# A decoder layer's expert FFN: the output projection of a chunk in one piece, in two banks

## The chip, the cores and the metric

The kernel runs on one core of a Trainium2 chip. The metric is the device time of one execution in microseconds (us); the kernel before takes 1669.93 us, the median of 3 runs (1666.84 to 1672.39). A core has a matrix engine (TensorE, PE in the profile, with its weight loads as PEld), VectorE (DVE), ScalarE (ACT), GpSimd (POOL) and SyncE (SP), which here only issues DMAs. Each engine works through its own queue in order; semaphores tie them together.

## The reference

The input x is 16 sequences of 256 tokens of width 256. Three residual stages follow each other, each on a layer-normed x:

```python
x = x + self_attention(layernorm(x))          # 16 heads of 16
x = x + cross_attention(ctx, layernorm(x))    # 8 heads of 64
x = x + ffn(layernorm(x))
```

The change lies in the FFN, a mixture of 16 experts over 8 slices ("heads") of 32 columns of each token:

```python
h = x @ Wm + bm
t = h.reshape(tokens * 8, 32)
w = softmax(t @ expert_emb)                    # 16 experts
topw, topi = top_k(w, 2)
hmid = gelu(einsum('td,edi->tei', t, W1) + b1) # every expert, 128 wide
eo = einsum('tei,eio->teo', hmid, W2) + b2
comb = sum of the two chosen eo, weighted by topw
out = comb.reshape(tokens, 256) @ Wo + bo
```

All is computed in float32 precision (the up projection as float16 pieces).

## The kernel before, in words

The FFN takes the 4096 tokens in 8 chunks of 512 (`CHUNKS`). A chunk has 32 groups (`GROUPS`): 8 heads times 4 groups of 4 experts. In the step of group n, TensorE's loop (`body` at L2255) makes the up projections of that group's four experts, in two pairs (`up`, L2196), and between them the two halves of the down projection of groups n-2 and n-1 (`down`, L2212). An up pair fills one of two double banks `ps_u`; ScalarE turns it into `act_out` by one GELU of 1024 columns (`gelu`, L2102), two per group; the next pair into the same banks waits for that GELU. The down projection goes into one of two banks `ps_e`; VectorE's `gate` (L2001) adds the bias, multiplies by the gate of the token and writes `pr`; GpSimd adds the four groups of a head (`add_groups`). TensorE's `combine(c, q)` folds four heads' sums into the bank `ps_y` (q=0 in step 26 of the chunk itself, q=1 in step 6 of the next), and VectorE copies them to `comb` (`evacuate_comb`).

The output projection of a chunk (`project_out`, L2243) is eight pieces: n (token half), t and k, each a 128x128 by 128x256 float32 product that the profile shows as two matmul records. They run in the next chunk's loop, at the ends of the steps in `OUT_STEPS` (L1783): the four pieces of n=0 in step 8, and those of n=1 in steps 11 and 12. Both halves are written into `ps_y`, so n=1 waits until VectorE has read n=0 (`finish(c-1, 0, 0)`, after gate 7). VectorE's `finish(c, n, part)` (L2017) adds the bias in part 0 (reading the bank) and x in part 1; the other three run after gates 23, 24 and 25 in the order (0,1), (1,0), (1,1). Until (1,0) has read `ps_y`, `combine(c, 0)` of step 26 waits.

Interleaved with this is the routing of the next chunks. It all goes through one bank, `ps_f`: transposes of the normed tokens for chunk c+2 (steps 27, 28), `project_h` (steps 30, 31 and, of chunk c+1, 1, 2), the logits of chunk c+1 (steps 4, 5), which VectorE reads after gates 4 and 6 (`less_maximum`, the second read ends with `less_max`), then nothing until `transpose_gates(c + 1)` in step 25. ScalarE's exponentials of the routing (`exponentials`, L2089) sit behind the GELUs of group 8; they need another activation table, so a table load stands ahead of them and another ahead of the next GELU. The rest of the routing is VectorE work after gates 8 to 22, by `ROUTE_STEPS`. The last chunk has no routing of a next one; its loop has steps 8, 11, 12 and 26 as the others. The order of each engine's work is written out by hand in the loops.

Of the kernel before, what the change touches and what calls it, by code (L numbers as in the profile page):

```python
# [36 lines left out]
CHUNKS = B * S // CH  # L37
# [1649 lines left out]
def ffn(nc, X, ident, x_raw, w1, h_parts, gates_t, Wm, bm, expert_emb, rank, W2, b2, Wo, bo, fold_in, out):  # L1687
# [9 lines left out]
    with Env(nc, "p3") as env:  # L1697
# [39 lines left out]
        ps_f = env.psum("f")  # L1737
        ps_u = [env.psum(f"u{i}", 2) for i in range(2)]
        ps_e = [env.psum(f"e{i}") for i in range(2)]
        ps_y = env.psum("y")  # L1740
# [12 lines left out]
        less_max = env.sem("less_max", 1, 1)  # L1753
# [3 lines left out]
        gT_ready = env.sem("gT_ready", 1, 1)  # L1757
# [16 lines left out]
        y_part = env.sem("y_part", 1)  # L1774
# [5 lines left out]
        TOP = 17  # L1780


        OUT_STEPS = (8, 8, 8, 8, 11, 11, 12, 12)  # L1783
        ROUTE_STEPS = (4, 6, 8, 9, *range(10, 21), 21, 22)
        ROUTE_FIRST = (11, 12, 14, 14, 15, 15, 16, 16, 17, 17, 18, 18, 19, 19, 20, 21, 22)

# [124 lines left out]
        def _(dve):  # L1911
# [10 lines left out]
            def normalise(c, tiles):  # L1922
                if c > 1:
                    dve.wait_ge(xnT_ps.sem, xnT_ps.at(2 * c))
                for t in tiles:
                    nc.vector.tensor_scalar(xn[:, t, :], X[:, bass.ds(CT_ * c + t, 1), :].rearrange("p a d -> p (a d)"),
                                            mv[:, bass.ds(CT_ * c + t, 1), 0:1].rearrange("p a d -> p (a d)"),
                                            rstd[:, bass.ds(CT_ * c + t, 1)],
                                            ALU.subtract, ALU.mult).then_inc(xn_ready.sem, 1)
# [60 lines left out]
            def route(c, s):  # L1990

                if s < 2:
                    less_maximum(c, s)
                elif s < 4:
                    softmax(c, s - 2)
                elif s < 15:
                    choose(c, (s - 4) // 6, (s - 4) % 6)
                else:
                    make_gates(c, s - 15)

            def gate(c, n):  # L2001

                h, g = divmod(n, G4)
                dve.wait_ge(e_ps.sem, e_ps.at(GROUPS * c + n + 1))
                if g == 0:

                    dve.wait_ge(gb_loaded[(HF * c + h) % 3].sem, 64 * ((HF * c + h) // 3 + 1))
                    dve.wait_ge(sum_ready.sem, sum_ready.at(8 * c + h - 1))
                nc.vector.scalar_tensor_tensor(pr[:, h % 2, g, :], ps_e[n % 2][:], b2c[:, g:g + 1], gb[:, (HF * c + h) % 3, g, :],  # L2009
                                               ALU.add, ALU.mult).then_inc(pr_ready.sem, 1)  # L2010

            def evacuate_comb(c, q):
                dve.wait_ge(c_ps.sem, c_ps.at(2 * c + q + 1))
                dve.wait_ge(y_ps.sem, y_ps.at(2 * c))
                nc.vector.tensor_copy(comb[:, q, :], ps_y[:]).then_inc(comb_ready.sem, 1)

            def finish(c, n, part):  # L2017

                if part == 0:
                    dve.wait_ge(y_ps.sem, y_ps.at(2 * c + n + 1))  # L2020
                    dve.wait_ge(y_stored[n].sem, y_stored[n].at(16 * c))
                    bank = ps_f if c == CHUNKS - 1 and n == 1 else ps_y
                    nc.vector.tensor_tensor(y[:, n, :, :], bank[:].rearrange("p (t d) -> p t d", t=2), bob[:], ALU.add  # L2023
                                            ).then_inc(y_part.sem, 1)
                else:
                    dve.wait_ge(y_part.sem, y_part.at(2 * c + n + 1))
                    nc.vector.tensor_tensor(y[:, n, :, :], y[:, n, :, :], X[:, bass.ds(CT_ * c + 2 * n, 2), :], ALU.add
                                            ).then_inc(y_ready.sem, 1)

            def body(c):  # L2030

                before, more = c > 0, c + 1 < CHUNKS
                steps = ROUTE_FIRST if c == 0 else ROUTE_STEPS
                for n in range(GROUPS):
                    gate(c, n)
                    if c + 2 < CHUNKS:
                        if c > 0 and n < CT_:
                            normalise(c + 2, (n,))
                        if c == 0 and n in (22, 23):
                            normalise(c + 2, (2 * n - 44, 2 * n - 43))  # L2040
                    if before and n == 5:
                        evacuate_comb(c - 1, 1)
                    if before and n == 7:
                        finish(c - 1, 0, 0)
                    if more:
                        for s, step_at in enumerate(steps):
                            if n == step_at:
                                route(c + 1, s)
                    if before and n in (23, 24, 25):
                        finish(c - 1, (n - 22) // 2, (n - 22) % 2)  # L2050
                    if n == 26:
                        evacuate_comb(c, 0)

# [2 lines left out]
            for c in range(CHUNKS):  # L2056
                body(c)
            evacuate_comb(CHUNKS - 1, 1)
            for n in range(2):
                for part in range(2):  # L2060
                    finish(CHUNKS - 1, n, part)
# [87 lines left out]
        def _(pe):  # L2149
# [39 lines left out]
            def transpose_gates(c):  # L2189
                pe.wait_ge(top_step.sem, top_step.at(TOP * c + TOP))  # L2190
                pe.wait_ge(less_max.sem, less_max.at(c + 1))
                for t in range(CT_):
                    ins = pe.transpose(ps_f[:, t * P:(t + 1) * P], gates[:, t, :], ident[:])  # L2193
                ins.then_inc(gT_ps.sem, 1)
# [48 lines left out]
            def project_out(c, n, t, k):  # L2243

                pe.wait_ge(comb_ready.sem, comb_ready.at(2 * c + 2))
                last = c == CHUNKS - 1
                if not last:
                    pe.wait_ge(y_part.sem, y_part.at(2 * c + n))
                bank = ps_f if last and n == 1 else ps_y
                ins = pe.matmul(bank[:, t * D:(t + 1) * D], comb[:, k, (2 * n + t) * P:(2 * n + t + 1) * P],  # L2250
                                wo[:, k, :], start=(k == 0), stop=(k == 1), skip_group_check=True)
                if t == 1 and k == 1:
                    ins.then_inc(y_ps.sem, 1)

            def body(c):  # L2255
                before, more = c > 0, c + 1 < CHUNKS
                for n in range(GROUPS):
                    for part in (1, 0):
                        i, m = 4 * n + 2 * (1 - part), n - 1 - part
                        up(c, i)  # L2260
                        up(c, i + 1)
                        if m >= 0:
                            down(c, m, part)
                        elif before:
                            down(c - 1, GROUPS + m, part)
                    if not before:
                        if n in (3, 4):
                            transpose_xn(1, n - 3)
                        if n in (6, 8):
                            for part in range(4):  # L2270
                                project_h(1, n // 2 - 3, part)
                        if n in (10, 11):
                            logits(1, (2 * n - 20, 2 * n - 19))
                    elif more:
                        if n in (1, 2):
                            for part in (2 * n - 2, 2 * n - 1):
                                project_h(c + 1, 1, part)
                        if n in (4, 5):
                            logits(c + 1, (2 * n - 8, 2 * n - 7))
                    if before and n == 6:  # L2280
                        combine(c - 1, 1)
                    if before:
                        for piece, out_step in enumerate(OUT_STEPS):
                            if n == out_step:
                                project_out(c - 1, piece // 4, piece // 2 % 2, piece % 2)
                    if more and n == 25:
                        transpose_gates(c + 1)
                    if c + 2 < CHUNKS:
                        if n in (27, 28):
                            transpose_xn(c + 2, n - 27)  # L2290
                        if n in (30, 31):
                            for part in (2 * n - 60, 2 * n - 59):
                                project_h(c + 2, 0, part)
                    if n == 26:
                        combine(c, 0)
# [7 lines left out]
            for n in range(2):  # L2303
                for t in range(2):
                    for k in range(2):
                        project_out(CHUNKS - 1, n, t, k)
# [57 lines left out]
```

## Time and profile before

| what | value |
|---|---|
| median of 3 runs | 1669.93 us |
| profiled execution, its time | 1664.64 us |
| its span in the trace | 1662.9 us |
| busy PE / ACT / DVE / POOL | 1525.0 / 1124.8 / 1037.1 / 723.3 us |
| FFN loop | from about 1035 us to the end |
| GELU (L2106) | x512, 1039 ns mean, 483.4 us busy, 64.0 us idle before them |
| up matmuls (L2207) | x4096, 321.2 us busy |
| down matmuls (L2222) | x4096, 317.7 us busy |

Busy shares over the whole span mix three stages. In the FFN the columns of the matmul rows are modelled ends, so "busy" of PE is not the engine at its peak; more is told by what each engine's idle time was ended by. A row of the timeline gives the start in us from the span's start, the length, the engine, the line, output and inputs, and how many instructions are merged; the bracket is the idle time of the engine before it and who ended it. ScalarE's rows that follow each other without a bracket ran without a pause.

### The profile page before, as it was taken

The page shows a single profiled execution, that of the slowest core. Times are in us where ns is not written, and L with a number is a line of the kernel's source. Part 1 is how long each engine was busy: PE and PEld are TensorE (multiplying, and loading weights), DVE is VectorE, ACT ScalarE, POOL GpSimd, SP SyncE. Part 2 cuts the span into 40 slices and gives each one's busy share as a digit, 9 for nine tenths or more (in the row PEclk, how much of TensorE's full clock was granted, in tenths as well). Part 3 has the DMA queues.
Part 4 walks back from the last instruction along what each step waited for, and adds up shares of the span by engine and source line. Part 5 has one row for each costly group of instructions (what it writes and reads, how often), then busy time and mean ns, then how long its engine had stood idle before and what let it go on. Part 6 is the DMA issues. An engine that isn't in the chain of part 4 may idle for free. (4 is left out here: it accounts for less than half of the span.)

```text
span 1662.9 us, 43929 instructions
## 1 busy us (share of the span) xinstructions
PE 1525.0 (92%) x16550; PEld 852.1 (51%) x16550; DVE 1037.1 (62%) x1545; ACT 1124.8 (68%) x1626; POOL 723.3 (43%) x658
## 2 busy tenths in 40 slices
PE   3899999983999999999999995789999989999998
PEld 2566666641555556665555662344444444444443
DVE  6777777754666666666666667174655646473734
ACT  2566666663655565555555652688989989898986
POOL 3333333311455555555555554234444434443543
PEclk8999999997999999999999997899999999999999
DMA  7211111101423322333233331655646565665662
GB/s 220 80 40 38 38 39 38 39 21 51 86 59 74 68 57 57 60 73 66 59 73 67 77 66 44 161 116 127 153 121 160 125 144 129 142 139 129 152 152 80
DMA packets 161595, 150.67 MB, mean 91 GB/s; under 512 B 26147, under 2 KB 126515, under 8 KB 161462
## 3 DMA queue, kind: packets, MB, share of 16 engines
q1 hardware_dynamic: 155814, 142.58, 37.4%
q10 hardware_dynamic: 5648, 6.23, 1.2%
q8 instruction: 94, 1.54, 0.4%
q14 instruction: 39, 0.32, 0.1%
HBM read 87.70 MB, written 10.50 MB: 59 GB/s over the span
## 5 line engine op out<-in xcount | busy, mean ns | idle before, releaser
L2106 ACT ACTIVATE p_act_out<-p_ps_u 128x1024 f32<-128x1024 f32 x512 | 483.4, 1039 | 64.0 <-PE p_ps_u L2207 63.6
L2009 DVE SCALAR_TENSOR_TENSOR p_pr<-p_ps_e,p_b2c,p_gb 128x512 f32<-128x512 f32 x256 | 192.1, 750 | 286.4 <-PE p_ps_e L2222 284.3
L2207 PE MATMUL p_ps_u<-p_hx,w 99*32 99x512 f16 x4096 | 321.2, 387 | 27.7 <-ACT p_act_out L2106 21.6
L2222 PE MATMUL p_ps_e<-p_act_out,p_w 128*32 128x256 f32 x4096 | 317.7, 383 | 10.4 <-DMA p_fold<-in_fold_in_dram 6.4
L1890 POOL TENSOR_TENSOR p_half<-p_pr 128x1024 f32<-128x1024 f32 x63 | 158.0, 2508 | 349.8 <-DVE p_pr L2009 324.7
L1244 POOL TENSOR_TENSOR p_half_sum<-p_prob 128x512 f32<-128x512 f32 x128 | 163.9, 1280 | 155.0 <-ACT p_prob L1342 154.6
L1071 DVE TENSOR_REDUCE p_nm<-p_ps_s 128x2 bf16<-128x1024 f32 x128 | 156.4, 1222 | 80.2 <-PE p_ps_s L1527 80.2
L365 DVE TENSOR_REDUCE p_nm<-p_ps_s 128x4 bf16<-128x1024 f32 x128 | 157.4, 1230 | 62.2 <-PE p_ps_s L657 62.1
L2222 PEld LDWEIGHTS p_ps_e<-p_act_out,p_w 128*32 128x32 f32 x4096 | 128.8, 111 | 117.0 <-issue 9.8
L2207 PEld LDWEIGHTS p_ps_u<-p_hx,w 99*32 99x32 f16 x4096 | 80.8, 96 | 185.1 <-ACT p_act_out L2106 103.8
L1342 ACT ACTIVATE p_prob<-p_ps_t 128x1024 f32<-128x1024 f32 x128 | 130.6, 1020 | 53.0 <-PE p_ps_t L1553 52.6
L518 ACT ACTIVATE p_prob<-p_ps_t 128x1024 f32<-128x1024 f32 x128 | 130.6, 1020 | 42.4 <-PE p_ps_t L688 42.2
L1077 DVE RECIPROCAL p_rec<-p_ps_o 128x256 f32<-128x256 f32 x64 | 112.5, 1757 | 59.7 <-PE p_ps_o L1570 59.7
L1553 PE MATMUL p_ps_t<-p_qs,p_ks 128*128 128x256 f16 (+1 forms) x1024 | 134.9, 273 | 2.3 <-ACT p_prob L1342 2.3
L1566 PE MATMUL p_ps_o<-p_prob,p_v 128*64 128x256 f32 x1024 | 127.9, 393 | 7.1 <-DVE p_on L1080 7.1
L446 POOL TENSOR_TENSOR p_parts<-p_qkf,p_parts 128x256 f16<-128x256 f32 x64 | 42.8, 669 | 173.6 <-ACT p_parts L500 173.6
L1553 PEld LDWEIGHTS p_ps_t<-p_qs,p_ks 128*128 128x128 f16 (+1 forms) x1024 | 99.7, 98 | 34.1 <-issue 2.7
L1331 ACT ACTIVATE p_v<-p_ps_p 128x512 f32<-128x512 f32 x64 | 37.9, 592 | 100.4 <-PE p_ps_p L1514 100.4
L1248 POOL TENSOR_TENSOR p_key_sum<-p_half_sum 128x256 f32<-128x256 f32 x128 | 93.8, 733 | 14.0 <-POOL p_half_sum L1244 5.9
L1566 PEld LDWEIGHTS p_ps_o<-p_prob,p_v 128*64 128x64 f32 x1024 | 69.3, 139 | 47.3 <-issue 17.1
L1894 POOL TENSOR_TENSOR p_sums<-p_half 128x512 f32<-128x512 f32 x63 | 85.4, 1355 | 4.9
L1062 DVE SCALAR_TENSOR_TENSOR p_kp<-p_ps_p,p_kp 128x512 f16<-128x512 f32 x64 | 44.3, 692 | 59.2 <-ACT p_kp L1324 59.2
(241 smaller groups left out, 2568.9 us busy)
## 6 DMA issues: line engine op xcount, KB each, us to landing
p_gb<-gates_t SPq DMA_DIRECT2D x256, 256.0 KB, 5.4
p_ks<-p_kp SPq DMA_DIRECT2D x192, 128.0 KB, 2.4
p_qs<-p_qp SPq DMA_DIRECT2D x192, 64.0 KB, 2.1
p_qs<-p_parts SPq DMA_DIRECT2D x192, 32.0 KB, 2.0
p_hx<-h_parts SPq DMA_DIRECT2D x192, 32.0 KB, 5.4
p_ks<-p_parts SPq DMA_DIRECT2D x186, 32.0 KB, 2.0
C<-in_ctx_dram ACTq DMA_DIRECT2D x4, 1024.0 KB, 11.7
out_dram<-p_y SPq DMA_DIRECT2D x16, 256.0 KB, 6.4
```

The costliest lines, as they stand in the source:

```text
L365: nc.vector.tensor_reduce(nm[:, half, :, :, u % HP].rearrange("p t h -> p h t"), ps_s[:].rearrange("p h (t k) -> p h t k", t=QT), AX, ALU. ...
L518: nc.scalar.activation(prob[:, u % 4], ps_t[:], ACT.Exp, scale=S_SCALE).then_inc(exp_done.sem, 1)
L1071: nc.vector.tensor_reduce(nm[:, j // 2, qt, 2 * (j % 2):2 * (j % 2) + 2], ps_s[:], AX, ALU.max, negate=True).then_inc(max_ready.sem, 1)
L1244: nc.gpsimd.tensor_tensor(half_sum[:], prob[:, h % 4, 0:2, :], prob[:, h % 4, 2:4, :], ALU.add).then_inc(half_ready.sem, 1)
L1342: nc.scalar.activation(prob[:, h % 4].rearrange("p k s -> p (k s)"), ps_t[:].rearrange("p a s -> p (a s)"), ACT.Exp, scale=S_SCALE2).then_ ...
L1553: ins = pe.matmul(ps_t[:, kt // 2, cols], k[:, h, kt * P:(kt + 1) * P], q[:, h, :], start=(n == 0), stop=(n == 1), skip_group_check=True)
L1566: pe.matmul(ps_o[DH2 * hh:DH2 * hh + DH2, 0:S], v[:, par, kt, h * DH2:(h + 1) * DH2], prob[:, h % 4, kt, :], start=(kt == 0), stop=(kt == ...
L1890: nc.gpsimd.tensor_tensor(half[:], pr[:, h % 2, 0:2, :], pr[:, h % 2, 2:4, :], ALU.add).then_inc(half_ready.sem, 1)
L2009: nc.vector.scalar_tensor_tensor(pr[:, h % 2, g, :], ps_e[n % 2][:], b2c[:, g:g + 1], gb[:, (HF * c + h) % 3, g, :], ALU.add, ALU.mult).th ...
L2106: nc.scalar.activation(act_out[:, i % 16:i % 16 + 2, :], ps_u[i // 2 % 2][:], ACT.Gelu, scale=1.0 / (H_SCALE * W_SCALE)).then_inc(gelu_don ...
L2207: ins = pe.matmul(ps_u[i // 2 % 2][rows, i % 2, :], w1[:, e, rows], hx[:, h, :], start=True, stop=True, skip_group_check=True)
L2222: ins = pe.matmul(ps_e[n % 2][HD * j:HD * (j + 1), cols], w2[:, 4 * g + j, :], act_out[:, (4 * n + j) % 16, cols], start=True, stop=True, ...
```

## The change

The four pieces of the first token half keep their place and their bank. The four of the second half follow them at once in step 8 and go into `ps_f`. They wait until VectorE has done its second read of the logits there (`less_max`; in the last chunk, which has no logits, for the evacuated gates and an earlier read of `ps_f`). VectorE reads `ps_f` after gate 23 and no longer after gate 24, and (0,1) takes the place after gate 24. `transpose_gates` of step 25, which writes `ps_f`, gets a wait for that read. The final chunk's last projection already used `ps_f` for its second half. No arithmetic and no DMA changes.

```diff
-        OUT_STEPS = (8, 8, 8, 8, 11, 11, 12, 12)
+        OUT_STEP = 8
@@ finish(c, n, part)
-                    bank = ps_f if c == CHUNKS - 1 and n == 1 else ps_y
+                    bank = (ps_y, ps_f)[n]
@@ VectorE's body
                     if before and n in (23, 24, 25):
-                        finish(c - 1, (n - 22) // 2, (n - 22) % 2)
+                        finish(c - 1, *((1, 0), (0, 1), (1, 1))[n - 23])
@@ transpose_gates(c)
                 pe.wait_ge(less_max.sem, less_max.at(c + 1))
+                if c > 1:
+                    pe.wait_ge(y_part.sem, y_part.at(2 * c - 2))
@@ project_out(c, n, t, k)
-                last = c == CHUNKS - 1
-                if not last:
-                    pe.wait_ge(y_part.sem, y_part.at(2 * c + n))
-                bank = ps_f if last and n == 1 else ps_y
+                if n == 1 and t == 0 and k == 0:
+
+                    if c + 2 < CHUNKS:
+                        pe.wait_ge(less_max.sem, less_max.at(c + 3))
+                    else:
+                        pe.wait_ge(gT_ready.sem, gT_ready.at(CHUNKS))
+                        pe.wait_ge(y_part.sem, y_part.at(2 * c))
+                bank = (ps_y, ps_f)[n]
@@ TensorE's body
-                    if before:
-                        for piece, out_step in enumerate(OUT_STEPS):
-                            if n == out_step:
-                                project_out(c - 1, piece // 4, piece // 2 % 2, piece % 2)
+                    if before and n == OUT_STEP:
+                        for piece in range(8):
+                            project_out(c - 1, piece // 4, piece // 2 % 2, piece % 2)
```

## Rows read from the trace of the kernel before

**Rows 1.** Windows from table load to table load: us, busy by engine, PEclk, DMA share, GB/s

```profile
1227.59:1303.42 75.83, 72.93 (x1102) 34.67 (x1101) 43.45 (x60) 68.13 (x76) 33.40 (x18) 1.00 0.60 140
1303.42:1382.64 79.22, 73.59 (x1102) 35.43 (x1101) 42.95 (x60) 68.38 (x76) 33.34 (x18) 1.00 0.60 135
```

**Rows 2.** Timeline, groups 8 and 9 of the third chunk

```profile
1226.75 0.68 DVE L1946 TENSOR_TENSOR p_w<-p_ps_f,p_top 128x512 f32<-128x512 f32 x1
1226.81 1.99 PE L2250 MATMUL p_ps_y<-p_wo,p_comb 128*128 128x256 f32 x8
1227.59 1.28 ACT L2091 ACT_TABLE_LOAD   x1
1228.74 0.62 PE L2207 MATMUL p_ps_u<-p_hx,w 99*32 99x512 f16 x8
...
1230.83 5.61 ACT L2106 ACTIVATE p_act_out<-p_ps_u 128x1024 f32<-128x1024 f32 x6
1231.90 0.12 PEld L2207 LDWEIGHTS p_ps_u<-p_hx,w 99*32 99x32 f16 x8 [1.73 <-ACT p_act_out L2106]
```

**Rows 3.** Timeline, groups 11 and 12 of the same chunk

```profile
1235.63 1.13 PE L2250 MATMUL p_ps_y<-p_wo,p_comb 128*128 128x256 f32 x4
1236.69 0.61 PE L2207 MATMUL p_ps_u<-p_hx,w 99*32 99x512 f16 x8
1237.36 1.94 ACT L2106 ACTIVATE p_act_out<-p_ps_u 128x1024 f32<-128x1024 f32 x2 [0.93 <-PE p_ps_u L2207]
...
1240.27 23.94 ACT L2106 ACTIVATE p_act_out<-p_ps_u 128x1024 f32<-128x1024 f32 x26 [0.97 <-PE p_ps_u L2207]
```

**Rows 4.** Windows, gates 9 to 22 and gates 11 to 22; columns as rows 1

```profile
1234.86:1262.64 27.78, 27.78 (x460) 12.04 (x456) 22.25 (x29) 25.88 (x29) 14.23 (x8) 1.00 0.75 169
1240.73:1262.64 21.91, 21.91 (x388) 9.03 (x384) 18.55 (x25) 21.91 (x25) 12.43 (x6) 1.00 0.81 168
```

**Rows 5.** Waits: engine line waited for: us in total, times, longest

```profile
PE p_ps_y L2234 <- DVE p_y L2023: 4.9, 7, 0.7
```

**Rows 6.** Timeline, groups 23 to 27 of the third chunk

```profile
1262.64 0.75 DVE L2009 SCALAR_TENSOR_TENSOR p_pr<-p_ps_e,p_b2c,p_gb 128x512 f32<-128x512 f32 x1 [0.41 <-PE p_ps_e L2222]
1263.41 0.66 PE L2193 MATMUL p_ps_f<-ident,p_gates 128*128 128x128 f32 x4
1264.10 0.60 ACT L2096 ACTIVATE p_gT<-p_ps_f 128x512 f32<-128x512 f32 x1
1264.66 0.32 PEld L2207 LDWEIGHTS p_ps_u<-p_hx,w 99*32 99x32 f16 x8
1265.12 0.75 DVE L2009 SCALAR_TENSOR_TENSOR p_pr<-p_ps_e,p_b2c,p_gb 128x512 f32<-128x512 f32 x1 [1.14 <-PE p_ps_e L2222]
1266.59 0.19 PEld L2234 LDWEIGHTS p_ps_y<-p_sums,p_fold 128*32 128x32 f32 x8 [1.16 <-issue]
1267.47 0.64 PE L2207 MATMUL p_ps_u<-p_hx,w 99*32 99x512 f16 x8
1268.16 1.02 ACT L2106 ACTIVATE p_act_out<-p_ps_u 128x1024 f32<-128x1024 f32 x1 [1.56 <-PE p_ps_u L2207]
```

**Rows 7.** Timeline, groups 6 and 7, where the fold (L2234) waits for nothing

```profile
1221.20 0.32 PEld L2207 LDWEIGHTS p_ps_u<-p_hx,w 99*32 99x32 f16 x8
...
1223.14 0.61 PE L2207 MATMUL p_ps_u<-p_hx,w 99*32 99x512 f16 x8
```

**Rows 8.** Timeline of ScalarE in the last chunk

```profile
1603.76 5.61 ACT L2106 ACTIVATE p_act_out<-p_ps_u 128x1024 f32<-128x1024 f32 x6 [1.84 <-PE p_ps_u L2207]
...
1640.44 9.27 ACT L2106 ACTIVATE p_act_out<-p_ps_u 128x1024 f32<-128x1024 f32 x10 [1.47 <-PE p_ps_u L2207]
```

**Rows 9.** Timeline of ScalarE at the start of the FFN

```profile
1031.54 1.28 ACT L2068 ACT_TABLE_LOAD   x1 [2.73 <-PEq L65]
1034.41 0.23 ACT L2068 ACTIVATE p_rstd<-p_var 128x32 f32<-128x32 f32 x1 [1.59 <-DVE p_var L1918]
```

**Rows 10.** A window across the start of the FFN; columns as rows 1

```profile
1000.00:1100.00 100.00, 66.63 (x762) 33.16 (x762) 47.21 (x95) 53.46 (x63) 34.31 (x31) 0.80 0.44 104
```

## The prediction, on record before the run

> **What bounds the kernel now.** I read the page first, only to see that everything the diff touches lies in the FFN's last 630 us. Then I cut one chunk out, by windows from one routing table load to the next [rows 1]: 75.83 us, of which PE is busy 72.93 and ScalarE 68.13, at granted clock 1.00, which is the upper level, 2.4 GHz. The other full periods are alike, but for one of 79.22. Neither engine is busy throughout. So the views that decide are the timelines, and in them who waits for whom.
>
> What they show is a seesaw. In plain groups ScalarE sets the pace: from gate 11 to gate 22 it has no idle time, 12 groups in 21.91 us [rows 4], so 1.83 us a group and 0.91 a GELU, and TensorE waits a little for it in each half step. ScalarE has a buffer of two GELUs, so whenever TensorE is given extra work above about a GELU's time, ScalarE idles and the chunk is longer by that idle time. Only where ScalarE itself is away is extra work on TensorE free. It is away at group 8: from the table load at 1227.59 to the next GELU at 1230.83 are 3.24 us [rows 2], and TensorE, having done its four pieces there, stands still for 1.73 us (PEld's bracket at 1231.90). The other four pieces come in groups 11 and 12, where ScalarE is at work: it idles 0.93 and 0.97 us [rows 3].
>
> **Part 1: the pieces leave groups 11 and 12.** Both idle times go: each stands in a stretch in which ScalarE otherwise runs without a pause, so 0.93 + 0.97 = 1.90 us off each chunk with this pattern. That is chunks two to seven, six times.
>
> **Part 2: four more pieces in group 8.** The first four are 8 records and take 1.93 us from the first to the next up matmul (1226.81 to 1228.74) [rows 2]; two pieces alone take 1.06 (1235.63 to 1236.69) [rows 3]. So 4 more records cost 0.87, a piece behind others 0.435, and four more 1.74 us. The up matmuls of group 9 then begin at 1228.74 + 1.74 = 1230.48. From an up pair's start to the GELU that it feeds are 0.67 us (1236.69 to 1237.36) [rows 3], so the GELU starts at 1231.15, where it now starts at 1230.83: 0.32 us is not hidden. TensorE's stall of 1.73 us is filled, and with both engines 0.3 us later the pace is ScalarE's again. Bounds: if the second half cost like pieces alone, 2 x 1.06 = 2.12, another 0.38 per chunk; if the wait in mid-piece stopped the queue as the pause ahead of such blocks does, some 0.4 more (the excess of 1.06 over 0.87 is 0.19, 0.4 is twice that). On the other side nothing can be gained beyond the 0.32. I take 0.32, by the nearest row, which is the same instruction in the same place.
>
> The new wait: the second half needs `less_max`. VectorE's second read of the logits (L1946) ends at 1226.75 + 0.68 = 1227.43 [rows 2], the second half begins after four pieces, at about 1226.81 + 1.74 = 1228.55. It is met 1.1 us early. Behind it in TensorE's queue stands all of group 9.
>
> ScalarE's GELU table load must not wait for the up matmuls, or it would move with them. Elsewhere it does not: the load of L2068 is over at 1032.82, and its own instruction waits then for VectorE until 1034.41, 1.59 us [rows 9]. The load runs first, the wait comes behind it.
>
> The table switch is also where a rule of the Trainium skill (ScalarE: Activation LUTs, "What ACT_TABLE_LOAD costs") speaks otherwise than the rows: it gives 1283 ns for the load and some 1380 ns of drain behind it, 2.66 us in all. This trace agrees on the 1.28 and shows no drain: two loads and the exponentials of 0.63 us fit in 3.24. With drains the absence would be 6.0 us, all eight pieces would be hidden, and the gain would be larger by 0.32 in six chunks, an estimate of 1.9 us.
>
> **Part 3: VectorE in groups 9 to 22.** The pauses at 11 and 12 also gave VectorE time. Between gates 9 and 22 it is busy 22.25 us of 27.78 [rows 4]; without the pauses, 14 groups x 1.83 = 25.6 us remain, 87%, and from gate 11 on it already runs at 18.55 of 21.91 without delaying anybody. I take nothing. If its longer operations push a gate over the moment at which its bank is wanted, this costs up to some 0.6 us a chunk (gate 0.75 plus an operation of 1.7 against 1.83): the upper end. GpSimd (14.23 of 27.78) has room. The DMAs keep their places in every queue; those behind the routing's low parts start up to 1.7 us later within a chunk, and their data is wanted a chunk later.
>
> **Part 4: the bank's reader moves a group up.** Now the fold of group 26 (L2234) waits for VectorE's read of `ps_y`, 4.9 us in 7 chunks [rows 5]. What that costs, in steps: without a wait, an up pair's weight load and the next group's first up matmul with the fold between are 1223.14 - 1221.20 = 1.94 us apart [rows 7]; with the wait 1267.47 - 1264.66 = 2.81 [rows 6]. So 0.87 us, which goes, as the read is now done a group sooner.
> In its place `transpose_gates` of group 25 waits for the same kind of read after gate 23. From gate 24's start to the fold's release are 1266.59 - 1265.12 = 1.47 us; from gate 23's start at 1262.64 that gives 1264.11, where the transposes now start at 1263.41 [rows 6]. So 0.70 us is added. Behind the transposes wait ScalarE's copy of the gates (now at 1264.10, then about 1264.8), two GELUs until about 1267.2, and the up matmuls of group 26; ScalarE is free again before the next up pair delivers, about 1268.0 against 1268.16 now. So 0.87 - 0.70 = 0.17 us is gained in six chunks. The stall is moved, not removed. The store of the gates goes out 0.7 us later and has until the next chunk.
>
> **Part 5: the last chunk.** It has no exponentials and no transposes. ScalarE idles 1.84 us behind the four pieces of group 8 [rows 8], and 0.93 and 0.97 again at 11 and 12. Eight at once: 1.84 + 1.74 = 3.58 against 3.74, 0.16 gained. The fold's wait goes with nothing in its place: 0.87 of its 1.47 [rows 8]. Together 1.03.
>
> **The sum.** Six chunks x (1.90 - 0.32 + 0.17) = 10.5, plus 1.03 = 11.5 us. The profiled execution took 1664.64 (span 1662.9), so it would take 1653.1. The median of the runs is 1669.93, 5.3 above the profiled one; the same gain off it gives 1658.4, which I forecast.
>
> **Rivals.**
> The table load waits with its GELU. Then it would begin only at 1231.15 and the GELU at 1232.45, 1.62 us late; six chunks keep 1.90 - 1.62 + 0.17 = 0.45 each, 3.7 in all with the last: 1666.2, no change that can be told. For it speaks that the GELU has two waits where L2068 has one, and that in this trace its up pair was always early; against it rows 9. The Trainium skill (ScalarE: Activation LUTs, "What happens when an exp ACTIVATE runs") puts the load right before the ACTIVATE, which leaves open on which side of a wait it lands. 4%.
> The seams cost more: 0.38 for the pieces, 0.4 at the new wait, or VectorE late by 0.6 in some chunks. Any two of them in six or seven chunks take 5 to 6 us: about 1664. 9%.
> Slower: sixteen large records in a row bring the granted clock down to 1.2 GHz in group 8. Eight pieces then take 6.96 in place of 3.48 us, 3.5 more; 1.90 + 0.17 - 0.32 - 3.5 is a loss of 1.7 a chunk, and with the last some 13 us in all: 1683. It decides from a block longer by 1.75 us on. Against it: 1.00 in every period with PE 96% busy [rows 1]; the low clock of 0.80 is seen where PE was busy 66.63 us of 100 [rows 10]. 2%.
> The change does less than it says: the second half in fact finds something else late in group 8 and shifts whole. No row speaks for it: 2%, at 1668.
>
> **How the numbers follow.** The forecast has 83%, the rest as above. Runs of the same program lie within 2.8 us of their median, and single pauses of TensorE that no engine ends make one period of 79.22 out of 75.83 [rows 1]; another draw of those moves the result by 2 or 3 us either way. Range: 1653 (the sum, the 1.9 hidden too and a good draw) to 1665 (the seams' case). A difference above 0.3%, 5.0 us, is what a measurement of this kernel can tell. The forecast and most of the seams' case are beyond it: faster 0.90, within 0.07, slower 0.03.
>
> **What would show it.** ScalarE's idle times behind groups 11 and 12 gone; 16 records of L2250 in one row of about 3.7 us; the GELU table load still next to the exponentials and the GELU behind it after a bracket of about 0.3; PE's wait on L2106 in group 10 gone; the wait of L2234 on L2023 gone and one of L2193 on L2023 there, six times 0.7; periods of about 74.1. I am wrong if the periods stay above 75, by a later table load, by a wait of L2250, or by VectorE's gates.

## The result and the profile after

The changed kernel takes 1652.6 us, the median of 4 runs (1649.73 to 1656.11), against 1670.5 us of 4 runs before: ratio 0.9893, 95% interval 0.9874 to 0.9913. Six more runs gave 1654.26 us and 0.9898, interval 0.9868 to 0.9928. The forecast was 1658.4 with a range of 1653 to 1665: the right sign and the right places, but 17.9 us gained where 11.5 were forecast, and the first median lies 0.4 us below the range. By how little is luck: the second median lies inside it, and so does 1653.8, the median of all ten runs. The profiled execution took 1653.87 us, 10.8 less than the profiled one before.

Windows of the profile after, from one routing table load to the next (columns as [rows 1]):

```profile
1225.62:1299.43 73.81, 72.21 (x1102) 34.49 (x1101) 43.15 (x60) 68.02 (x77) 33.53 (x18) 1.00 0.63 144
1299.43:1374.10 74.67, 72.76 (x1102) 35.25 (x1101) 43.12 (x60) 68.23 (x77) 33.48 (x18) 1.00 0.61 143
1230.24:1257.58 27.34, 27.34 (x484) 11.42 (x480) 22.92 (x32) 27.34 (x30) 18.82 (x10) 1.00 0.81 182
```

The first row answers the first of [rows 1]: 75.83 us have become 73.81, 2.02 less, with the same 1102 matmul records. Three of the five full periods have exactly this length; I call it the undisturbed period. The second row is the chunk that took 79.22. The third row is the stretch behind the table switch: ScalarE busy through all of 27.34 us, VectorE for 22.92, 84%, and nobody waits for it.

The timeline of groups 8 and 9 in the same chunk, beside [rows 2]:

```profile
1224.78 0.68 DVE L1946 TENSOR_TENSOR p_w<-p_ps_f,p_top 128x512 f32<-128x512 f32 x1
1224.85 1.99 PE L2256 MATMUL p_ps_y<-p_wo,p_comb 128*128 128x256 f32 x8
1225.62 1.28 ACT L2091 ACT_TABLE_LOAD   x1
1226.68 1.89 PE L2256 MATMUL p_ps_f<-p_wo,p_comb 128*128 128x256 f32 x8
1226.91 0.63 ACT L2091 ACTIVATE p_w<-p_w 128x512 f32<-128x512 f32 x1
1227.56 1.28 ACT L2106 ACT_TABLE_LOAD   x1
1228.50 0.61 PE L2209 MATMUL p_ps_u<-p_hx,w 99*32 99x512 f16 x8
1229.16 31.27 ACT L2106 ACTIVATE p_act_out<-p_ps_u 128x1024 f32<-128x1024 f32 x34 [0.32 <-PE p_ps_u L2209]
```

Here the sum of part 2 can be read off. From the first piece to the next up matmul there are 1228.50 - 1224.85 = 3.65 us, forecast 1.93 + 1.74 = 3.67. The second half starts without a bracket: L1946 was over at 1224.78 + 0.68 = 1225.46, 1.2 us earlier. The GELU's table load runs at 1227.56, straight behind the exponentials and 1.5 us before its up matmuls are done; the GELU follows with the bracket of 0.32. And then 34 GELUs without a pause, where [rows 3] had 6, 2 and 26.

Groups 23 to 27, beside [rows 6]:

```profile
1258.87 0.75 DVE L2009 SCALAR_TENSOR_TENSOR p_pr<-p_ps_e,p_b2c,p_gb 128x512 f32<-128x512 f32 x1 [0.41 <-PE p_ps_e L2224]
1259.53 0.68 DVE L2023 TENSOR_TENSOR p_y<-p_ps_f,p_bob 128x512 f32<-128x512 f32 x1
1260.33 0.42 PEld L2195 LDWEIGHTS p_ps_f<-ident,p_gates 128*128 128x128 f32 x4 [1.11 <-issue]
1260.36 0.63 PE L2195 MATMUL p_ps_f<-ident,p_gates 128*128 128x128 f32 x4 [0.66 <-DVE p_y L2023]
1261.02 0.60 ACT L2096 ACTIVATE p_gT<-p_ps_f 128x512 f32<-128x512 f32 x1 [0.59 <-PE p_ps_f L2195]
1262.45 0.33 PEld L2236 LDWEIGHTS p_ps_y<-p_sums,p_fold 128*32 128x32 f32 x8
1264.18 1.04 ACT L2106 ACTIVATE p_act_out<-p_ps_u 128x1024 f32<-128x1024 f32 x1 [0.65 <-PE p_ps_u L2209]
```

The fold of group 26 starts without a wait. The gates' transposes wait instead, 0.66 us, for the same kind of read, and ScalarE's copy of the gates behind them. The stall has moved a group up, as forecast. Over the whole run the waits say the same, beside [rows 5]:

```profile
PE p_ps_f L2195 <- DVE p_y L2023: 3.9, 6, 0.7
ACT p_gT L2096 <- PE p_ps_f L2195: 4.0, 7, 0.6
```

So the mechanism is there. The rest of this document is about the 6.4 us that the sum did not have, and about what each part of the change is worth.

### The profile page after: what moved, and what is told of

It reads as the page before. It is cut to its first block and busy times, and to the rows that moved or that the text cites. A ratio compares the mean times of both kernels' runs of the same rounds, so it can differ in the third digit from the quotient of the medians.

```text
span 1652.0 us, 43881 instructions
## 1 busy us (share of the span) xinstructions
PE 1519.7 (92%) x16550; PEld 851.3 (52%) x16550; DVE 1035.4 (63%) x1545; ACT 1125.2 (68%) x1626; POOL 724.6 (44%) x658
## 3 DMA queue, kind: packets, MB, share of 16 engines
q8 instruction: 94, 1.54, 0.4%
## 6 DMA issues: line engine op xcount, KB each, us to landing
C<-in_ctx_dram ACTq DMA_DIRECT2D x4, 1024.0 KB, 11.6
```

## The experiments

Theory A is the timelines': the change is worth what an undisturbed period and the last chunk lose, 6 x 2.02 + 1.23 = 13.4 us. The 1.23 are from the last chunk's pause behind group 6 to the one behind group 26: 1640.44 - 1598.15 = 42.29 us before [rows 8 for the first number], 1629.63 - 1588.57 = 41.06 after.

```profile
1598.15 3.77 ACT L2106 ACTIVATE p_act_out<-p_ps_u 128x1024 f32<-128x1024 f32 x4 [0.61 <-PE p_ps_u L2207]
```

```profile
1588.57 3.78 ACT L2106 ACTIVATE p_act_out<-p_ps_u 128x1024 f32<-128x1024 f32 x4 [0.61 <-PE p_ps_u L2209]
1629.63 9.28 ACT L2106 ACTIVATE p_act_out<-p_ps_u 128x1024 f32<-128x1024 f32 x10 [0.61 <-PE p_ps_u L2209]
```

Theory B adds that the kernel before also had pauses of TensorE which no engine ends, bound to places in its instruction stream, and that it lost these by chance. Theory C is that the first four runs were a lucky draw. The runs came in series, and the kernel before ran in each; the ratios are to the kernel before of the same series.

| kernel | undisturbed period | median us (runs) | ratio to before, interval |
|---|---|---|---|
| before, in three series | 75.83 | 1671.22 (23), 1670.05 (16), 1669.29 (26) | |
| before again | 75.83 | 1668.25 (12) | 0.9986 (0.9964, 1.0008) |
| changed, again | 73.81 | 1654.26 (6) | 0.9898 (0.9868, 0.9928) |
| early read | 73.12 | 1649.97 (6) | 0.9875 (0.9845, 0.9904) |
| sooner read only | 74.92 | 1663.62 (12) | 0.9955 (0.9936, 0.9975) |
| two banks, spread | 75.62 | 1664.61 (6) | 0.9961 (0.9947, 0.9974) |
| twelve pieces | 75.54 | 1672.17 (1) | |
| one bank, step 9 | 74.98 | 1664.07 (10) | 0.9969 (0.9948, 0.9990) |
| before, +128 instructions | 75.82 | 1672.13 (9) | 1.0017 (1.0005, 1.0029) |
| changed, +128 | 73.81 | 1658.33 (4) | 0.9934 (0.9917, 0.9950) |
| before, +64 | 75.83 | 1669.09 (12) | 0.9994 (0.9976, 1.0011) |
| changed, +64 | 73.81 | 1655.98 (6) | 0.9917 (0.9895, 0.9939) |
| early read, +64 | 73.12 | 1651.22 (9) | 0.9905 (0.9876, 0.9935) |

**The two kernels once more.**

> The changed kernel once more, for a tighter ratio and a second trace. Theory A (timelines): an undisturbed period (one routing table load to the next) is 75.83 us before and 73.81 after, 2.02 less, six times, and the last chunk 1.23 less; with nothing else changed the kernel is faster by 13.4 us, ratio 0.992. Rival B: the order of TensorE's queue also has fewer or other pauses that no engine ends (instruction supply), so that the typical gain is 18 us, ratio 0.989, and over several traces the sum of (period minus the undisturbed one) is larger before than after. Rival C: the first comparison was a lucky draw of four runs, and the ratio comes back to 0.992.

> The kernel before against itself: ratio 1.000 by all theories. Its trace is a second draw of the pauses. B expects periods disturbed by 8 us or more in sum, A and C about as in the first trace, where the five periods lie 4.0 us above five times 75.83.

The six new runs lie 17.0 us below the 23 runs of the kernel before in their series and 14.0 below the 12 of "before again". The kernel before against itself shows how far medians go, 3 us in one series. The first interval, 0.9874 to 0.9913, lies above A's gain (13.4 us is a ratio of 0.992); the second, 0.9868 to 0.9928, contains it. So C is not excluded: part of the first result can be the draw of its four runs. The second trace of the kernel before, with the two periods that answer to [rows 1]:

```profile
1232.51:1308.33 75.82, 72.92 (x1102) 34.58 (x1101) 43.45 (x60) 68.14 (x76) 33.41 (x18) 1.00 0.59 141
1308.33:1388.85 80.52, 73.56 (x1102) 35.00 (x1101) 43.09 (x60) 68.35 (x77) 33.36 (x18) 1.00 0.59 133
```

The long chunk is the same chunk in both executions, 79.22 and 80.52, and so is the next but shorter excess (76.39 and 77.19). In the changed kernel the first of them is 74.67 in one trace and 75.42 in the other, the second 74.48 and 74.03. Taken over both chunks, the excess over the undisturbed period is 4.0 and 6.1 us before, 1.5 and 1.8 after: 3.3 us less. But this is only a part of the execution. Behind the last table load, the two traces of the changed kernel have 4.8 and 1.8 us above what A leaves (128.03 - 2.02 - 1.23 = 124.78), those of before 0 and 1.7. With that stretch the excess is 4.0 and 7.7 us before, 6.4 and 3.6 after, so 0.9 us less on average. The traces therefore show no 3 us that the kernel before lost and the changed one does not.

What the excess consists of can be seen in the weight loads' timeline of the kernel before's second trace; the first trace has the same pause at the same instruction, 2.26 us (the row by itself):

```profile
1338.58 0.12 PEld L2207 LDWEIGHTS p_ps_u<-p_hx,w 99*32 99x32 f16 x8 [0.35 <-ACT p_act_out L2106]
1340.85 0.16 PEld L2222 LDWEIGHTS p_ps_e<-p_act_out,p_w 128*32 128x32 f32 x8 [2.15 <-issue]
```

```profile
1336.10 0.16 PEld L2222 LDWEIGHTS p_ps_e<-p_act_out,p_w 128*32 128x32 f32 x8 [2.26 <-issue]
```

A down projection, all of whose operands were ready, begins 2.15 us late, and nothing that the profile names had to be waited for. In the first trace's pause, which ends at 1336.10, one packet of the instruction queue falls into 1333.5 to 1334, with the DMA engines 65% busy with other transfers and 11% with it:

```profile
q1 hardware_dynamic: 70, 0.10, 65.1%
q8 instruction: 1, 0.02, 11.0%
```

The columns are packets, MB and the share of 16 engines in that half microsecond. The profile's page counts 94 such packets with 1.54 MB, 16 KB each. The Trainium skill (Runtime: NRT & Kernel Launch, "Instruction fetch mechanics") says that each engine refills its instruction memory in blocks of 16 KiB, 256 instructions, by its own DMA queue, and that crossing a block costs little. The packets agree in size, and most of them are followed by no long pause: 57 lie between 1151.8 and 1640 us in the trace before, one about every 8.5 us, with two pauses above 1.25 us.

```profile
q8 instruction: 57, 0.93, 0.8%
```

The packets also tell what the pauses wait for. In the 14 traces of this case, 22 pauses of the weight loads above 1.25 us stand behind the second table load of the FFN with no releaser named. Each of the 22 ends 1.2 to 1.7 us after such a packet has ended. With packets 8.5 us apart that is no chance: these pauses are most likely waits for the next block of instructions. In the longest pause, 4.38 us in the shifted kernel below (1581.2 to 1585.58), the packet itself starts only 1.7 us into the pause. So a crossing can hold TensorE up for as much as 4.4 us here, where the block comes late.

The place of a pause belongs to the program; its length does not. The kernel "sooner read only" below has TensorE's queue unchanged and pauses at the same instruction as the kernel before, for 1.32 us and not 2.26 or 2.15:

```profile
1334.40 0.16 PEld L2222 LDWEIGHTS p_ps_e<-p_act_out,p_w 128*32 128x32 f32 x8 [1.32 <-issue]
```

The changed kernel's two traces share a pause at one instruction too, 2.97 and 1.32 us:

```profile
1545.63 0.20 PEld L2224 LDWEIGHTS p_ps_e<-p_act_out,p_w 128*32 128x32 f32 x8 [2.97 <-issue]
```

```profile
1547.18 0.16 PEld L2224 LDWEIGHTS p_ps_e<-p_act_out,p_w 128*32 128x32 f32 x8 [1.32 <-issue]
```

**Where the blocks end.** To test B, a count of met waits was put at the head of TensorE's FFN queue, where it waits for data anyway; nothing else changes. Two waits fit into one instruction: the profile's instruction count rises by 128, from 43929 to 44057.

```diff
+            for i in range(256):
+                pe.wait_ge(h_ps.sem, 1)
             for c in range(CHUNKS):
                 body(c)
```

> The kernel before with 128 more instructions (waits that are met) at the head of TensorE's FFN queue, where it waits for data anyway: everything behind is shifted by half an instruction block of 16 KB. Both traces of the kernel before have a pause of 2.2 us at the same instruction (group 20 of the fourth chunk, ended by nothing the profile shows) and one of 1.4 and 2.7 us some 18 us later. Theory B (instruction blocks that arrive late when the DMA queues are full): these two go or come up at other instructions, the period of that chunk is no longer 79.2 to 80.5, the undisturbed one stays 75.83. Rival: they belong to the data or the semaphores, and stay where they are.

> The same 128 instructions ahead of the changed kernel's FFN. Undisturbed period 73.81 by all theories. Its pauses are 0.64 and 0.75 to 1.04 us at two instructions of the fourth chunk in both traces, and one of 1.3 to 3.0 in the seventh. Theory B: other places and another sum; if kernel before with the shift gets faster by about 3 us and this one does not, what the change won beyond 13.4 us was a draw of block boundaries. Rival (no draw): the difference between both shifted kernels is again 17 us.

> The kernel before with 64 more met waits at the head of TensorE's FFN queue, a quarter of an instruction block: a third draw of block boundaries for the kernel before. By the theory of boundaries: undisturbed period 75.83, pauses of above 0.6 us at other instructions than in both shifts so far, time within 1666 to 1674.

> The changed kernel with the same 64. By the theory of boundaries the difference to the kernel before with the same shift scatters around 13.4 us (17 without a shift, 13.8 with 128): 9 to 18. Rival (the change itself removes 3 to 4 us more than the periods show): again 16 to 18.

The windows of the kernel before with 128 more, its second and fourth period, and with 64 more, its fourth:

```profile
1149.89:1228.50 78.61, 73.59 (x1102) 35.16 (x1101) 43.46 (x60) 68.23 (x77) 33.37 (x18) 1.00 0.57 136
1304.32:1381.58 77.26, 73.27 (x1102) 34.92 (x1101) 43.45 (x60) 68.28 (x77) 33.38 (x18) 1.00 0.61 138
```

```profile
1303.74:1379.58 75.84, 72.97 (x1102) 34.98 (x1101) 43.45 (x60) 68.17 (x77) 33.42 (x18) 1.00 0.63 141
```

The chunk of 79.22 and 80.52 has 77.26 and 75.84 now, and with 128 more a chunk that was clean has 78.61. The pause at the down projection is gone. With 128 more, the ones above 1.5 us that no engine ends stand at other instructions:

```profile
1200.53 0.14 PEld L2222 LDWEIGHTS p_ps_e<-p_act_out,p_w 128*32 128x32 f32 x3 [2.19 <-issue]
1339.94 0.09 PEld L2207 LDWEIGHTS p_ps_u<-p_hx,w 99*32 99x32 f16 x1 [1.59 <-issue]
1585.58 0.11 PEld L2222 LDWEIGHTS p_ps_e<-p_act_out,p_w 128*32 128x32 f32 x1 [4.38 <-issue]
```

So these pauses go with the place in the instruction stream, not with the data or the semaphores. That much of B is shown. That B explains the difference between 13.4 and 17.9 is not. With the blocks drawn anew, twice, the medians differ by 1672.13 - 1658.33 = 13.8 and 1669.09 - 1655.98 = 13.1 us; without a shift by 14 to 18. It is the changed kernel that moved, from 1652.6 and 1654.26 to 1658.33 and 1655.98, and not the kernel before, which stayed within 1668.3 to 1672.1; the expectation looked for the opposite, that the kernel before would get faster by about 3. So the kernel before was not the unlucky one. In the traces, from the second table load to the end, the changed kernel is shorter by 14.2 us without a shift (mean of two traces each), by 15.4 with 128 and by 15.3 with 64 more, so there the gain does not shrink with the shift. The excess over A's undisturbed stretches goes from 3.6 to 11.2 us in these eight traces, and the intervals of the second ratio and of both shifted ones contain A's 0.992. I take from this that the change's own worth is the 13.4 us of the undisturbed stretches. The 0.6 to 4.5 us above it are the size of the draw of runs and pauses, and which of the two made them stays open. Why a block comes late (what else is in the DMA queues at that moment) was not tried.

**The parts of the change, one at a time.**

```diff
# sooner read only, on the kernel before
-                        finish(c - 1, (n - 22) // 2, (n - 22) % 2)
+                        finish(c - 1, *((1, 0), (0, 1), (1, 1))[n - 23])
```

> The kernel before with one edit alone: VectorE reads the second half after gate 23 in place of 24, all in one bank, no wait at the transposes. Theory A: the fold's wait goes, 0.87 us in seven chunks, period 74.96, 6.1 us in all, ratio 0.9963. Rival: the fold then waits for its own sums or TensorE gives the time back to ScalarE, 3 us or less.

The period is 74.92, 0.91 less, where 0.87 was expected; the fold's weight load follows without a wait:

```profile
1263.50 0.68 DVE L2023 TENSOR_TENSOR p_y<-p_ps_y,p_bob 128x512 f32<-128x512 f32 x1
1264.30 0.60 ACT L2096 ACTIVATE p_gT<-p_ps_f 128x512 f32<-128x512 f32 x1
1265.72 0.33 PEld L2234 LDWEIGHTS p_ps_y<-p_sums,p_fold 128*32 128x32 f32 x8
```

With one bank the gates' transposes have nothing to wait for, so ScalarE's copy has no bracket. It is the cheapest part of the change: 0.9 us a chunk for the order of three VectorE instructions.

```diff
# two banks, spread: on the changed kernel
-        OUT_STEP = 8
+        OUT_STEPS = (8, 8, 8, 8, 11, 11, 12, 12)
```

> The changed kernel, but with the four pieces of the second half (in their own bank) back in groups 11 and 12. It undoes the gathering alone. Theory A: the two pauses of ScalarE come back, 1.03 + 1.08 us measured from GELU start to GELU start against 0.917 a GELU, and the 0.30 us behind the exponentials goes: undisturbed period 73.81 + 1.81 = 75.62, some 12 us above the changed kernel, ratio to before about 0.997. Rival: the second bank itself, not the place, brought the gain; then the period stays below 74.5.

75.62, as expected to the hundredth. ScalarE's timeline shows both pauses of [rows 3] again:

```profile
1236.55 5.61 ACT L2106 ACTIVATE p_act_out<-p_ps_u 128x1024 f32<-128x1024 f32 x6
1243.08 1.94 ACT L2106 ACTIVATE p_act_out<-p_ps_u 128x1024 f32<-128x1024 f32 x2 [0.93 <-PE p_ps_u L2209]
1245.98 23.94 ACT L2106 ACTIVATE p_act_out<-p_ps_u 128x1024 f32<-128x1024 f32 x26 [0.97 <-PE p_ps_u L2209]
```

The place brings 1.81 us a period. The second bank by itself costs time: this kernel differs from "sooner read only" (74.92) in the bank and in the wait of the transposes that comes with it, and its period is 0.70 longer. In time, this kernel gains 5.4 us in its series and the changed one 17.0 in its own, 11.6 apart, where the periods say 12.

```diff
# one bank, step 9: on the kernel before
-        OUT_STEPS = (8, 8, 8, 8, 11, 11, 12, 12)
+        OUT_STEPS = (8, 8, 8, 8, 9, 9, 9, 9)
```

> The kernel before with the second half's pieces in step 9, in the one bank, so that they wait for VectorE's read of the first half there. It tells what the second bank is worth. By the timelines: the read ends 1.3 us after TensorE has finished the other work of step 9, the pieces' 1.93 us follow, and ScalarE idles some 1.3 us in group 10; the two pauses of 1.03 and 1.08 go. Undisturbed period 75.83 - 2.11 + 1.3 = 75.0, 0.8 better than before and 0.3 worse than gathering in two banks without the sooner read (73.81 + 0.17 with the fold's wait = 74.0) would suggest by 1.0. Rival: TensorE's stall of 1.7 us hides the pieces here too, period 74.0, and the second bank is worth nothing.

74.98 against 75.0. What that is worth of the gathering is shown by its timeline:

```profile
1229.04 0.68 DVE L2023 TENSOR_TENSOR p_y<-p_ps_y,p_bob 128x512 f32<-128x512 f32 x1
1229.87 1.97 PE L2250 MATMUL p_ps_y<-p_wo,p_comb 128*128 128x256 f32 x8 [0.71 <-DVE p_y L2023]
1232.43 8.36 ACT L2106 ACTIVATE p_act_out<-p_ps_u 128x1024 f32<-128x1024 f32 x9 [1.16 <-PE p_ps_u L2207]
```

Part of the cover is lost to the wait for the read (0.71) and the pieces behind it stick out, 1.16 us. So the second bank is what lets the whole other half of the projection use ScalarE's absence: the gathering brings 0.85 us a period without it (75.83 to 74.98), 1.81 with it. Against this stand the 0.70 that the bank costs at the transposes. One bank with step 9 and the sooner read together was not run; if the terms add, its period is 74.98 - 0.91 = 74.07, an estimate, only 0.26 above the changed kernel. The second bank pays in full only once its read is moved away from the transposes, as in the better version below.

```diff
# twelve pieces, on the changed kernel
-                        for piece in range(8):
+                        for piece in (0, 1, 0, 1, 0, 1, 2, 3, 4, 5, 6, 7):
```

> The changed kernel with twelve pieces in group 8 (the first two are repeated twice more; same output). Theory A: ScalarE's absence is used up by eight, so each further piece shows in full, 0.435 us: bracket behind the GELU table load 0.32 + 1.74 = 2.06, undisturbed period 75.55; the table load itself stays at 1.9 us behind the exponentials' load. Rival: there is still cover, or ScalarE makes the time up later: period below 75.

```profile
1230.60 3.72 PE L2256 MATMUL p_ps_y<-p_wo,p_comb 128*128 128x256 f32 x16
1234.16 1.89 PE L2256 MATMUL p_ps_f<-p_wo,p_comb 128*128 128x256 f32 x8
1233.32 1.28 ACT L2106 ACT_TABLE_LOAD   x1
1236.64 3.77 ACT L2106 ACTIVATE p_act_out<-p_ps_u 128x1024 f32<-128x1024 f32 x4 [2.04 <-PE p_ps_u L2209]
```

The bracket is 2.04 (2.06 expected) and the period 75.54: four more pieces cost 1.73 us, their full time. Eight pieces fill the table switch and stick out by 0.3 us. The load of the table starts at 1233.32, more than 3 us before its GELU, though its up matmuls come late by 2 us: the rival of the waiting table load is excluded a second time.

**A better version.** VectorE idles around group 7 (1.81 us ahead of gate 8 before the change), so it can read the second half there.

```diff
# early read, on the changed kernel
                     if before and n == 7:
                         finish(c - 1, 0, 0)
+                        finish(c - 1, 1, 0)
...
-                    if before and n in (23, 24, 25):
-                        finish(c - 1, *((1, 0), (0, 1), (1, 1))[n - 23])
+                    if before and n in (24, 25):
+                        finish(c - 1, n - 24, 1)
```

> The changed kernel with VectorE's read of the second half (1,0) directly behind (0,0) after gate 7, so that no read of a bank stands near groups 23 to 26. Theory A: the wait of the gates' transposes (0.70 us of delay, 0.59 of bracket ahead of ScalarE's copy of the gates) goes in six chunks and nothing takes its place, period 73.1, 4.2 us less than the changed kernel in all, ratio to before 0.9895 by A alone or 0.987 with B. Rival: the gates themselves (L1987, after gate 22) are the next to be late and keep half of the wait, or VectorE after gate 7 is late for gate 8 and 0.5 us come back there: 73.5.

> The version with VectorE's early read, with the 64 instructions: period 73.12, 0.69 below the changed kernel, so 4.2 us less than the changed kernel with the same shift, give or take 4 for the boundaries; ratio to before 0.990 or less.

The period is 73.12, shorter by the 0.69 that the transposes' wait had cost, and nothing is late in its place: ScalarE's copy of the gates runs without a bracket.

```profile
1267.45 0.60 ACT L2097 ACTIVATE p_gT<-p_ps_f 128x512 f32<-128x512 f32 x1
1268.02 1.03 ACT L2107 ACTIVATE p_act_out<-p_ps_u 128x1024 f32<-128x1024 f32 x1
```

The median is 1649.97 us, 4.3 below the changed kernel in the same series, and 4.8 below it with 64 more instructions, where 6 x 0.69 = 4.1 were expected. The runs overlap, so it is the periods that show the gain. Behind the last table load its first trace has 124.13 us, where A leaves 124.78 - 0.69 = 124.09, which bears out A's figure for the last chunk. It has the lowest median of all kernels here, 1.25% under the kernel before.

## Why the prediction was off, step by step

- **Part 1, the pauses at 11 and 12: right place, size too small.** I took the brackets, 0.93 + 0.97 = 1.90. A bracket counts from the shown end of the GELU before, and GELUs that follow each other overlap by 0.1 us (x2 are 1.94 long, but 0.917 apart). From start to start: 1237.36 - 1230.83 = 6.53 for six GELUs, 1.03 more than 5.50, and 1240.27 - 1237.36 = 2.91 for two, 1.08 more than 1.83. So 2.11, which the spread version confirmed. In seven chunks 1.5 us were missing. This is the term of the sum that was mis-sized: 1.90 for 2.11.
- **Part 2, four more pieces: right.** 3.65 us for 3.67, bracket 0.32 for 0.32; the twelve pieces gave the same 0.43 for each further one. The new wait was met 1.2 us early (1.1).
- **Part 3, VectorE: right.** 84% busy without the pauses (87% forecast), and in neither trace does TensorE wait for a gate.
- **Part 4, the reader moved: right in kind and nearly in size.** 0.66 on the transposes for 0.70, the fold's wait gone. The experiment on the read alone gives 0.91 for the 0.87.
- **Part 5, the last chunk: 1.23 for 1.03**, by the same mistake as in part 1.
- **The rivals.** The table load does not wait (1227.56 against a GELU at 1229.16, and again with twelve pieces). The clock stayed at 1.00 in every period of the changed kernel shown, so sixteen records in a row do not bring it down. The seams cost nothing.
- **How the numbers follow: the step that failed.** Two things failed. The sum was 11.5 where the terms as measured give 13.4, most of the difference by part 1. With that the forecast would have been about 1656.5, inside a range that still ended at 1653. What was missing beyond it is the allowance for pauses and runs. I let the pauses move the result by 2 or 3 us either way, and took runs to lie within 2.8 us of their median, where already the run of 1666.84 was 3.1 below 1669.93. What the runs showed is more: up to 10.6 us from the median in one series of the kernel before, medians of the changed kernel from 1652.6 to 1658.33 over three layouts of the stream, and 3.6 to 11.2 us of excess in single traces. I also took the profiled gain over to the median as it was: the profiled pair gained 10.8 us, the medians 17.9. That the profiled gain is so near to 11.5 is luck, as the changed kernel's profiled execution lost 2.4 us more to pauses than the one before. A better forecast was 1656.5 with a range down to about 1650.

## What to carry to other kernels

- Where two engines feed each other through two buffers, look for the place where one is away (here a table switch of 3.24 us), and put the other's extra work there, in one block up to that length. A second bank allows it, and costs a wait of its own wherever its read stands in the way (0.70 us a chunk here). Beyond the length each piece costs its full time.
- A read that frees a bank belongs where its engine idles, not where the bank is wanted next; otherwise the wait only changes its owner. Take a pause's price from start to start of the instructions around it, not from the idle bracket.
- One long period among equal ones, ended by nothing, deserves a second trace and a look at the instruction queue's packets: if the pause stands in the same place behind a packet, its place belongs to the program, and any change may win or lose it. A few met waits at the head of a queue give another draw. Then add up all stretches before saying which kernel lost by it.

## What was not expected of the hardware

TensorE paused up to 4.4 us for an instruction with all operands ready, in an unrolled stream, each of the 22 pauses above 1.25 us until 1.2 to 1.7 us after a 16 KB packet of the instruction queue had ended. The places move with the instruction count: with 128 more, the pause in group 20 of the fourth chunk was gone, and others stood in the second and seventh chunks and at another instruction of the fourth. Over three layouts of each program the undisturbed periods stayed within 0.01 us of 75.83 and 73.81, while the medians moved by 4 us (1668.25 to 1672.13) and by 6 us (1652.6 to 1658.33). For effects below 0.3% of this kernel the period is the measure, not the time.
